# Sending tile 3's stacks ahead of b1, b2 and the norm rows, and taking tile 1's queries ahead of the keys of tiles 2 and 3

## The chip, the cores and the metric

The kernel runs on all eight cores of one Trainium2 chip. Each core takes 8 of the 64 sequences, and no core talks to another. The metric is the device time of the slowest core, in microseconds. A core has TensorE (PE) for matrix products, VectorE (DVE), ScalarE (ACT) and GpSimd (POOL) for the rest, and SyncE (SP), which here issues every DMA.

## What is computed

A decoder layer with three blocks, each followed by a residual sum and a layer norm without weights:

```python
x = _layernorm(x + _L0_attn_ref(x, Wq, Wkv, Wo, bo))          # every key is masked: each token gets the mean value
x = _layernorm(x + _L0_xattn_ref(x, ctx, Wq, bq, ..., Wo, bo)) # 8 heads of 8 channels, over the 256 features as time
x = _layernorm(x + _L0_ffn_ref(x, w1, b1, ln_g, ln_b, w2, b2)) # 256 -> 1024 -> 256, ternary weights, 8-bit activations

# inside the cross attention
q = _apply_rotary(q_emb, split_heads(_proj(x, Wq, bq)))
k = _apply_rotary(k_emb, split_heads(_proj(c, Wk, bk)))
scores = jnp.einsum('bhtc,bhsc->bhts', q, k) / math.sqrt(K_CH)
p_attn = jax.nn.softmax(scores, axis=-1)
out = jnp.einsum('bhts,bhsc->bhtc', p_attn, v)

# inside the feed-forward
h = jax.nn.silu(bitlinear158(x, w1, b1))
h = jax.nn.gelu(h, approximate=False)
h = layer_norm(h, ln_g, ln_b)
return bitlinear158(h, w2, b2)
```

## The kernel before

A core's 8 sequences are four **tiles** of two sequences (128 rows of 256). Each engine runs a list of instructions that is written out by hand; a semaphore wait in front of an instruction holds up everything behind it on that engine. There is no scheduler: the order of the calls in each engine's block is the order on the chip.

For each tile t the front part of the cross attention goes like this:

- PE projects the keys (`project_k`) and, once the first norm of the tile is done, the queries (`project_q`, two matmuls into the bank `misc`).
- DVE rotates them (`rotate_k`, `rotate_q`: two instructions each), GpSimd adds the halves of k and splits k and q into a high and a low 16-bit part (`split_k`, `split_q`; for tile 0 DVE does the queries).
- SP copies the parts into **stacks** (`stack_part`: `k_stack` and `q_stack`, four DMAs each), from which PE makes the scores.
- DVE takes the largest key and query (`largest_k`, `bound_rows`), PE sums them (`sum_bounds`), and DVE's `judge` writes a flag `wild`, by which each tile takes its ordinary or its general path. With these inputs all four take the ordinary one. There are three judgements: tile 0, tile 1, and tiles 2 and 3 together.
- `first_statistics`, GpSimd's `power` (an inverse square root) and `first_norm` make the first norm that `project_q` reads.

PE then runs the attention in **sets**, four to a tile and numbered 0 to 15: `score_set(s)` (8 matmuls, line 713), and `weigh(s)` (16 matmuls, line 730, probabilities times values) one set later. ScalarE takes two exponentials of 128x1024 for each set (line 500). Between the sets `fill` puts other work of PE at fixed places:

```python
if (t, j, late) == (0, 0, False):
    pe.wait_ge(wild_made, 1)
    project_q(1)
if (t, j, late) == (0, 1, True):
    sum_bounds(1)
if (t, j, late) == (0, 2, True):
    pe.wait_ge(wild_made, 2)
    project_q(2)
```

So on PE the order is set 0, `project_q(1)`, set 1, `weigh(0)`, `sum_bounds(1)`, set 2, `weigh(1)`, `project_q(2)`, set 3, `weigh(2)`, `project_q(3)`, set 4. `sum_bounds(1)` waits for DVE's `bound_rows(1)`; `project_q(2)` waits for `judge(1)` (`wild_made` 2) and for `first_norm(2)`.

A tile's scores start when all eight DMAs of its stacks have landed. After set 15 come `up(0)` to `up(3)` (line 793 and 795, the first feed-forward product), `turn_tokens`, and then the hidden part and the second product. `up(0)` reads the nine `b1_rows`; GpSimd's `add_b2(0)` waits for `b2`, with `power2(1)` behind it, whose result DVE's `second_norm(1)` needs; DVE's `centre_hidden(0)` and `hidden_norm(0)` wait for the norm rows `ln_g` and `ln_b`.

Of the kernel before, what the change touches and what calls it, by code (L numbers as in the profile page):

```python
# [28 lines left out]
P = 128  # L29
# [18 lines left out]
PARTS = 3  # L48
# [10 lines left out]
def build(nc, x, ctx_in, attn_w, qk_w, rope, vo_w, bo_attn, w1t, w2t, b1, ln_g, ln_b, b2, out):  # L59
    with ExitStack() as stack:  # L60
# [33 lines left out]
        b1_parts = sb("b1_parts", [P, PARTS, KCH], BF16)  # L94
# [6 lines left out]
        b2_s = sb("b2_s", [P, DIM])  # L101
# [169 lines left out]
        @block.sync  # L271
        def _(sp):
            rest = slice(1, TILES)
            sp.dma_start(x_s[:, 0, :], x[:, 0, :]).then_inc(x_loaded[0], 16)
            def load_attn_w(i):
                sp.dma_start(attn_w_s[:, i, :, :].rearrange("p m n -> p (m n)"),
                             attn_w[:, 2 * DIM * i:2 * DIM * i + 2 * DIM]).then_inc(attn_w_loaded[i], 16)

            load_attn_w(0)
            sp.dma_start(ctx_s[:, 0, :], ctx_in[:, 0, :]).then_inc(ctx_loaded[0], 16)  # L280
            sp.dma_start(qk_w_s[:, :], qk_w).then_inc(qk_w_loaded, 16)
            load_attn_w(1)
            sp.dma_start(bo_row[:, :], bo_attn.partition_broadcast(1)).then_inc(bo_attn_loaded, 16)
            sp.dma_start(rope_s[:, :, :], rope).then_inc(rope_loaded, 16)
            sp.dma_start(vo_w_s[:, :], vo_w).then_inc(vo_w_loaded, 16)
            sp.dma_start(ctx_s[:, rest, :], ctx_in[:, rest, :]).then_inc(ctx_loaded[1], 16)
            sp.dma_start(x_s[:, rest, :], x[:, rest, :]).then_inc(x_loaded[1], 16)
            sp.dma_start(w_raw[:, 0, :], w1t).then_inc(w_loaded[0], 16)

            def stack_part(parts, part, made, t, slots, stack, stacked):  # L290

                sp.wait_ge(made, t + 1)
                for s in range(SLOTS):
                    if slots[s] == part:
                        sp.dma_start(stack[s::SLOTS, :, :], parts[t][:, part, :]).then_inc(stacked[t], 16)

            for t in range(TILES):
                stack_part(k_parts, 0, k_high, t, K_PART, k_stack[t], k_stacked)
                stack_part(k_parts, 1, k_low, t, K_PART, k_stack[t], k_stacked)
                if t == 1:  # L300

                    sp.dma_start(w_raw[:, 1, :], w2t).then_inc(w_loaded[1], 16)
                    sp.dma_start(b1_s[:, :], b1).then_inc(b1_loaded, 16)
                stack_part(q_parts, 0, q_high, t, Q_PART, q_stack[t], q_stacked)
                stack_part(q_parts, 1, q_low, t, Q_PART, q_stack[t], q_stacked)
                if t == 2:
                    for row in range(PARTS * PARTS):
                        if row == 0:
                            sp.wait_ge(b1_split, 2 * PARTS - 1)
                        sp.dma_start(b1_rows[row:row + 1, :], b1_parts[:, row % PARTS, :]).then_inc(b1_spread, 16)  # L310
                    sp.dma_start(b2_s[:, :], b2.partition_broadcast(P)).then_inc(b2_loaded, 16)
                    sp.dma_start(ln_g_s[:, :], ln_g.partition_broadcast(P)).then_inc(ln_g_loaded, 16)
                    sp.dma_start(ln_b_s[:, :], ln_b.partition_broadcast(P)).then_inc(ln_b_loaded, 16)
            for t in range(TILES):
                sp.wait_ge(out_made, t + 1)
                sp.dma_start(out[:, t, :], finished[t][:, :]).then_inc(stored[t], 16)
            for t in range(TILES):
                sp.wait_ge(stored[t], 16)
# [3 lines left out]
        def _(pool):  # L322
# [23 lines left out]
            def split_q(t):  # L346
                pool.wait_ge(q_ready, t + 1)
                nc.gpsimd.tensor_scalar(q_parts[t][:, 0, :], q[t][:, :], 1.0, 0.0, ALU.mult, ALU.add).then_inc(q_high, 1)
                pool.wait_ge(q_high, t + 1)
                nc.gpsimd.tensor_tensor(q_parts[t][:, 1, :], q[t][:, :], q_parts[t][:, 0, :],  # L350
                                        ALU.subtract).then_inc(q_low, 1)
# [45 lines left out]
            def power(t, made, var, rstd, done):  # L397
                after(pool, made, t + 1)
                nc.gpsimd.tensor_tensor(rstd[:, t:t + 1], var[:, t:t + 1], minus_half[:, :], ALU.pow).then_inc(done, 1)  # L399
# [34 lines left out]
            nc.gpsimd.tensor_scalar(eye_b16[:, :], eye_s, 1.0, 0.0, ALU.mult, ALU.add).then_inc(eye_b16_made, 1)  # L434
            split_k(1)
            power(1, var1_made, var1, rstd1, rstd1_made)
            split_k(2)
            split_q(1)
            power(2, var1_made, var1, rstd1, rstd1_made)
            power(3, var1_made, var1, rstd1, rstd1_made)  # L440
            split_k(3)
# [549 lines left out]
        def _(dve):  # L991
# [293 lines left out]
            first_norm(1)  # L1285
            first_sum(2)
            first_sum(3)
            rotate_k(2)
            if_wild(dve, dve_wild, 0, lambda: largest_scores(0), calm)

            largest_k(1)
            rotate_k(3)
            rotate_q(1)
            bound_rows(1)
            first_statistics(2)
            first_statistics(3)
            judge(1)
            first_norm(2)
            first_norm(3)
            rotate_q(2)  # L1300
# [139 lines left out]
```

## Time and profile before

| | before |
|---|---|
| time, median of 3 runs | 117.97 us (117.96 to 119.62) |
| time of the profiled execution | 118.43 us |
| span of its slowest core (core 0) | 116.7 us |
| spans of its eight cores | 108.5 to 116.7 us |
| PE, ACT, DVE, POOL busy on core 0 | 72%, 62%, 62%, 46% |

The time is the span of the slowest core and 1.73 us around it (118.43 - 116.7). No engine is busy all the time, and the cores, which run the same program on data of the same size, differ by 8 us. So what counts is who waits for whom, and on which core.

### The profile page before, as it was taken

The numbers are of one execution on the slowest core, as the hardware profiler recorded it, in microseconds if no ns is written. First come the engines' busy times: TensorE is split into PE (matmuls) and PEld (weight loads), VectorE is DVE, ScalarE is ACT, GpSimd is POOL, SyncE is SP. The second block draws the span as 40 slices with busy tenths as digits, with TensorE's granted clock in tenths as the row PEclk, the third lists the DMA queues.
The fourth block names the chain that finished last, engine by engine and source line by source line (L and its number), as shares of the span: only waits on it lengthen the run. The fifth ranks groups of instructions, "written<-read, shape, count | busy, mean of one in ns | idle before, by whom it ended". The sixth has DMA issues, their size and how long they took to land. (4 is left out here: it accounts for less than half of the span.)

```text
span 116.7 us, 2118 instructions; the slowest of 8 cores (108.5 to 116.7 us)
## 1 busy us (share of the span) xinstructions
PE 84.5 (72%) x704; PEld 53.5 (46%) x704; DVE 72.1 (62%) x216; ACT 72.9 (62%) x110; POOL 53.3 (46%) x110
## 2 busy tenths in 40 slices
PE   4959999986699789797059999987739320588800
PEld 4956898862244454443024533543525210476500
DVE  1010759779959612497205695287959786999880
ACT  5001127859489989979037389649991999769200
POOL 8602269634685395028200074017687238840340
PEclk9996799999679999999855589999996785559975
DMA  3999933239332121048900000000000000000022
GB/s 67 157 202 276 324 146 98 60 93 303 108 99 65 46 28 11 17 149 122 277 20 6 0 0 0 6 0 3 0 0 0 0 0 0 0 0 0 6 89 97
DMA packets 8654, 8.39 MB, mean 72 GB/s; under 512 B 2241, under 2 KB 7362, under 8 KB 8386
## 3 DMA queue, kind: packets, MB, share of 16 engines
q1 hardware_dynamic: 8642, 8.23, 26.7%
q8 instruction: 7, 0.11, 0.4%
q14 instruction: 5, 0.04, 0.2%
HBM read 5.59 MB, written 0.52 MB: 52 GB/s over the span
## 5 line engine op out<-in xcount | busy, mean ns | idle before, releaser
L500 ACT ACTIVATE probs<-score 128x1024 f32<-128x1024 f32 x32 | 31.3, 1039 | 10.4 <-PE score L713 10.3
L730 PE MATMUL pv<-probs,v_cols 128*32 128x256 f32 x256 | 19.7, 431 | 2.3 <-ACT probs L500 1.6
L630 PE MATMUL score<-ones_mean 128*128 128x128 f32 x54 | 11.8, 381 | 1.5 <-DVE mean_block L1268 1.5
L630 PEld LDWEIGHTS score<-ones_mean 128*128 128x128 f32 x54 | 10.9, 288 | 2.6 <-DVE mean_block L1268 1.5
L730 PEld LDWEIGHTS pv<-probs,v_cols 128*32 128x32 f32 x256 | 7.4, 118 | 10.2 <-issue 4.0
L713 PE MATMUL score<-q_stack,k_stack 32*128 32x256 f16 x128 | 7.4, 305 | 5.0 <-DMA q_stack<-q_parts 4.5
L399 POOL TENSOR_TENSOR rstd<-var,minus_half 128x1 f32<-128x1 f32 x8 | 4.6, 572 | 10.3 <-DVE var L1015 10.3
L359 POOL TENSOR_SCALAR u_parts<-u_col 128x3 bf16<-128x3 f32 x4 | 1.1, 285 | 17.8 <-DVE u_col L1179 17.8
L822 PE MATMUL misc<-ternary,shared 128*128 128x256 f16 x16 | 2.9, 345 | 5.4 <-ACT shared L550 5.4
L713 PEld LDWEIGHTS score<-q_stack,k_stack 32*128 32x128 f16 x128 | 2.2, 95 | 9.5 <-DMA k_stack<-k_parts 4.9
L403 POOL TENSOR_TENSOR rstd<-var,minus_half 128x2 f32<-128x2 f32 x4 | 2.8, 704 | 7.5 <-DVE var L1156 7.5
L524 ACT ACTIVATE w_raw<-score,scale 128x1024 f32<-128x1024 f32 x4 | 4.5, 1118 | 2.6 <-PE score L795 2.6
L333 POOL TENSOR_TENSOR x_s<-x_s,bo_attn_s 128x256 f32<-128x256 f32 x4 | 3.0, 782 | 5.7 <-ACT bo_attn_s L567 4.9
L743 PE MATMUL misc<-vo_w_s,o_raw 128*128 128x72 f32 x32 | 5.3, 317 | 0.5 <-DVE y L1148 0.3
L1205 DVE SCALAR_TENSOR_TENSOR w_raw<-hz,rstdh,ln_b_s 128x1024 f32<-128x1024 f32 x4 | 5.1, 1277 | 0.7 <-POOL rstdh L399 0.7
L743 PEld LDWEIGHTS misc<-vo_w_s,o_raw 128*128 128x128 f32 x32 | 4.7, 225 | 1.7 <-ACT o_raw L506 0.8
L1197 DVE SCALAR_TENSOR_TENSOR hz<-w_raw,mean_h,ln_g_s 128x1024 f32<-128x1024 f32 x4 | 5.0, 1282 | 0.6 <-POOL mean_h L381 0.6
L795 PE MATMUL score<-ternary,xq_t 128*128 128x512 f16 x16 | 5.3, 414 | 0.0
L480 ACT COPY v_cols<-score 128x128 f32<-128x128 f32 x8 | 1.8, 280 | 5.6 <-PE score L679 5.6
L1188 DVE TENSOR_SCALAR xq_t<-misc 128x256 f16<-128x256 f16 x2 | 0.6, 292 | 7.4 <-PE misc L778 7.4
L416 POOL TENSOR_SCALAR w_raw<-w_raw,w_inv 128x1024 f32<-128x1024 f32 x4 | 4.4, 1125 | 1.4 <-DVE w_step L1123 1.4
L1208 DVE TENSOR_REDUCE toph<-w_raw 128x1 f32<-128x1024 f32 x4 | 4.9, 1220 | 0.1
(170 smaller groups left out, 211.3 us busy)
## 6 DMA issues: line engine op xcount, KB each, us to landing
w_raw<-w1t SPq DMA_DIRECT2D x1, 1024.0 KB, 10.9
k_stack<-k_parts SPq DMA_DIRECT2D x16, 64.0 KB, 1.9
q_stack<-q_parts SPq DMA_DIRECT2D x16, 64.0 KB, 2.1
w_raw<-w2t SPq DMA_DIRECT2D x1, 1024.0 KB, 5.9
attn_w_s<-attn_w SPq DMA_DIRECT2D x2, 256.0 KB, 5.1
ln_g_s<-ln_g SPq DMA_DIRECT2D x1, 512.0 KB, 7.5
ln_b_s<-ln_b SPq DMA_DIRECT2D x1, 512.0 KB, 8.9
out<-x SPq DMA_DIRECT2D x4, 128.0 KB, 2.5
```

The costliest lines, as they stand in the source:

```text
L399: nc.gpsimd.tensor_tensor(rstd[:, t:t + 1], var[:, t:t + 1], minus_half[:, :], ALU.pow).then_inc(done, 1)
L416: nc.gpsimd.tensor_scalar(raw, raw, w_inv[:, i:i + 1], ROUND32, ALU.mult, ALU.add).then_inc(w_round, 1)
L500: nc.scalar.activation(probs[n % RING][:, :, :], score[n % SCORE_PAIRS][:, :, :], ACT.Exp, scale=SCALE).then_inc(exped, 1)
L524: nc.scalar.activation(hidden[t], pair[:, :, :].rearrange("p a n -> p (a n)"), ACT.Silu, scale=scale1[:, t:t + 1]).then_inc(silu_made, 1)
L630: nc.tensor.matmul(bank[:, 0:P], ones_mean[:, :], ones_mean[:, :], start=True, stop=True)
L713: last = nc.tensor.matmul(bank, k_stack[t][rows, j, keys], q_stack[t][rows, j, :], start=True, stop=True)
L730: last = nc.tensor.matmul(pv[ROWS * i:ROWS * i + ROWS, j // 2, :], v_cols[t][:, half, QUAD * j + i, :], weights, start=(half == 0 and j % ...
L743: last = nc.tensor.matmul(misc[:, at:at + PAIRS // 2 * V_COLS], o_raw[b][:, P * half:P * half + P], used_rows, start=True, stop=True)
L795: last = nc.tensor.matmul(pair[:, half, :], xq_t[t][:, m, :], w1q[:, m, columns], start=False, stop=(m == 1))
L1197: nc.vector.scalar_tensor_tensor(hz[t % 2][:, :], hidden[t], mean_h[:, t:t + 1], ln_g_s[:, :], ALU.subtract, ALU.mult).then_inc(hz_made, 1)
L1205: nc.vector.scalar_tensor_tensor(hy[t], hz[t % 2][:, :], rstdh[:, t:t + 1], ln_b_s[:, :], ALU.mult, ALU.add).then_inc(hy_made, 1)
L1208: nc.vector.tensor_reduce(toph[:, t:t + 1], hy[t], AX.X, ALU.max, apply_absolute_value=True).then_inc(toph_made, 1)
```

## The change

SP issues tile 3's eight stack DMAs before the nine `b1_rows`, `b2`, `ln_g` and `ln_b`. DVE takes `rotate_q(1)` and `bound_rows(1)` ahead of `rotate_k(2)` and `rotate_k(3)`, `judge(1)` ahead of `first_statistics(3)`, and `rotate_k(3)` after it. GpSimd takes `split_q(1)` ahead of `split_k(2)`. No instruction is added or removed.

```diff
                 stack_part(q_parts, 1, q_low, t, Q_PART, q_stack[t], q_stacked)
-                if t == 2:
-                    for row in range(PARTS * PARTS):
...
-                    sp.dma_start(ln_b_s[:, :], ln_b.partition_broadcast(P)).then_inc(ln_b_loaded, 16)
+            for row in range(PARTS * PARTS):
...
+            sp.dma_start(ln_b_s[:, :], ln_b.partition_broadcast(P)).then_inc(ln_b_loaded, 16)
...
             power(1, var1_made, var1, rstd1, rstd1_made)
+            split_q(1)
             split_k(2)
-            split_q(1)
...
             first_sum(3)
-            rotate_k(2)
             if_wild(dve, dve_wild, 0, lambda: largest_scores(0), calm)
 
             largest_k(1)
-            rotate_k(3)
             rotate_q(1)
             bound_rows(1)
+            rotate_k(2)
             first_statistics(2)
+            judge(1)
             first_statistics(3)
-            judge(1)
+            rotate_k(3)
             first_norm(2)
```

SP's queue from tile 2's queries on, before:

```order
L295 DMA q_stack2<-q_parts2 32x4x256 x4
L310 DMA b1_rows<-b1_parts 1x128x8 x9
L311 DMA b2_s<-b2 128x256
L312 DMA ln_g_s<-ln_g 128x1024
L313 DMA ln_b_s<-ln_b 128x1024
L295 DMA k_stack3<-k_parts3 32x4x256 x4
L295 DMA q_stack3<-q_parts3 32x4x256 x4
```

and now:

```order
L295 DMA q_stack2<-q_parts2 32x4x256 x4
L295 DMA k_stack3<-k_parts3 32x4x256 x4
L295 DMA q_stack3<-q_parts3 32x4x256 x4
L309 DMA b1_rows<-b1_parts 1x128x8 x9
L310 DMA b2_s<-b2 128x256
L311 DMA ln_g_s<-ln_g 128x1024
L312 DMA ln_b_s<-ln_b 128x1024
```

The eight stack DMAs of tile 3 have moved past twelve others.

DVE from the largest key of tile 1 to the second judgement, before (`bound_top1` and `wild1` are `judge(1)`, `x12` and `x13` the sums of tiles 2 and 3; `rotate_k(2)`, the pair `k_rot00`, `k_rot10`, stands ahead of the first row):

```order
L1050 TENSOR_REDUCE top_k<-k_full1 128x1
L1033 SCALAR_TENSOR_TENSOR k_rot01<-k_raw3,qk_w_s,rope_s 128x256
L1035 SCALAR_TENSOR_TENSOR k_rot11<-k_raw3,qk_w_s,rope_s 128x256
L1033 SCALAR_TENSOR_TENSOR q_rot0<-misc,qk_w_s,rope_s 128x256
L1068 TENSOR_TENSOR q1<-q_rot0,q_rot1 128x256
L1080 TENSOR_SCALAR bound<-top_q,top_k 128x1
L1009 BN_STATS stats1<-x12 128x6
L1009 BN_STATS stats1<-x13 128x6
L1088 TENSOR_SCALAR wild1<-bound_top1 1x1
```

and now, the same instructions and the two pairs of key rotations:

```order
L1049 TENSOR_REDUCE top_k<-k_full1 128x1
L1032 SCALAR_TENSOR_TENSOR q_rot0<-misc,qk_w_s,rope_s 128x256
L1067 TENSOR_TENSOR q1<-q_rot0,q_rot1 128x256
L1079 TENSOR_SCALAR bound<-top_q,top_k 128x1
L1032 SCALAR_TENSOR_TENSOR k_rot00<-k_raw2,qk_w_s,rope_s 128x256
L1034 SCALAR_TENSOR_TENSOR k_rot10<-k_raw2,qk_w_s,rope_s 128x256
L1008 BN_STATS stats1<-x12 128x6
L1087 TENSOR_SCALAR wild1<-bound_top1 1x1
L1008 BN_STATS stats1<-x13 128x6
L1032 SCALAR_TENSOR_TENSOR k_rot01<-k_raw3,qk_w_s,rope_s 128x256
L1034 SCALAR_TENSOR_TENSOR k_rot11<-k_raw3,qk_w_s,rope_s 128x256
```

Both pairs of key rotations now stand between tile 1's bound and `first_norm(2)`, which follows the last row.

## Rows read from the trace of the kernel before

**Rows 1.** Spans and mean granted TensorE clock of four cores.

```profile
core 0: 116.7 us, clock 0.849
core 3: 113.0 us, clock 0.874
...
core 6: 108.5 us, clock 0.888
core 7: 112.6 us, clock 0.911
```

**Rows 2.** PE of core 0: start, duration, instructions [idle before, releaser].

```profile
59.52 0.62 PE L713 MATMUL score<-q_stack,k_stack 32*128 32x256 f16 x8 [4.47 <-DMA q_stack<-q_parts]
...
71.17 0.39 PE L793 MATMUL score<-b_rows,u_t 9*128 9x512 bf16 x1
```

**Rows 3.** Core 0 by stretches, with PE's granted clock before the last two columns.

```profile
60.00:65.00 5.00, 4.98 (x39) 2.74 (x35) 1.50 (x4) 3.95 (x5) 0.00 (x0) 0.50 0.02 3
```

**Rows 4.** SP's queue of core 0: start, time to issue, what.

```profile
36.24 3.96 SPq L295 DMA_DIRECT2D q_stack<-q_parts  x4
40.25 6.88 SPq L310 DMA_DIRECT2D b_rows<-b_parts  x9
...
49.41 3.99 SPq L295 DMA_DIRECT2D k_stack<-k_parts  x4
53.45 2.61 SPq L295 DMA_DIRECT2D q_stack<-q_parts  x4
```

**Rows 5.** PE of core 6, first set of tile 3 and `up(0)`.

```profile
54.24 0.41 PE L713 MATMUL score<-q_stack,k_stack 32*128 32x256 f16 x8
...
63.02 0.39 PE L793 MATMUL score<-b_rows,u_t 9*128 9x512 bf16 x1
```

**Rows 6.** PE of core 3, first set of tile 3 and `up(0)`.

```profile
57.64 0.41 PE L713 MATMUL score<-q_stack,k_stack 32*128 32x256 f16 x8 [1.38 <-DMA q_stack<-q_parts]
...
66.09 0.39 PE L793 MATMUL score<-b_rows,u_t 9*128 9x512 bf16 x1
```

**Rows 7.** PE of core 7, first set of tile 3.

```profile
57.40 0.41 PE L713 MATMUL score<-q_stack,k_stack 32*128 32x256 f16 x8 [1.50 <-DMA q_stack<-q_parts]
```

**Rows 8.** PE of core 3, `project_q(1)`, `sum_bounds(1)`, `project_q(2)`.

```profile
27.42 1.13 PE L686 MATMUL misc<-tokens,qk_w_s 128*128 128x256 f32 x4
...
32.22 0.20 PE L693 MATMUL misc<-qk_w_s,bound 128*1 128x16 f32 x2 [1.65 <-DVE bound L1080]
...
34.35 1.10 PE L686 MATMUL misc<-tokens,qk_w_s 128*128 128x256 f32 x4 [0.60 <-DVE tokens L1028]
```

**Rows 9.** DVE of core 3, `rotate_k(2)` to `first_norm(2)` and `first_norm(3)`.

```profile
26.78 0.47 DVE L1033 SCALAR_TENSOR_TENSOR k_rot<-k_raw,qk_w_s,rope_s 128x256 f32<-128x256 f32 x1
27.17 0.47 DVE L1035 SCALAR_TENSOR_TENSOR k_rot<-k_raw,qk_w_s,rope_s 128x256 f32<-128x256 f32 x1
...
28.52 0.69 DVE L1033 SCALAR_TENSOR_TENSOR k_rot<-k_raw,qk_w_s,rope_s 128x256 f32<-128x256 f32 x1
29.14 0.89 DVE L1035 SCALAR_TENSOR_TENSOR k_rot<-k_raw,qk_w_s,rope_s 128x256 f32<-128x256 f32 x1
29.95 0.47 DVE L1033 SCALAR_TENSOR_TENSOR q_rot<-misc,qk_w_s,rope_s 128x256 f32<-128x256 f32 x1
...
33.81 1.31 DVE L1028 TENSOR_SCALAR tokens<-x,mv,rstd 128x256 f32<-128x256 f32 x2
```

**Rows 10.** GpSimd of core 3, `power(2)` and the start of `split_k(3)`.

```profile
32.98 0.55 POOL L399 TENSOR_TENSOR rstd<-var,minus_half 128x1 f32<-128x1 f32 x1 [0.47 <-DVE var L1015]
...
34.24 0.73 POOL L337 TENSOR_TENSOR k_full<-k_rot 128x256 f32<-128x256 f32 x1
...
36.19 0.20 POOL L359 TENSOR_SCALAR b_parts<-b_s 128x8 bf16<-128x8 f32 x1
```

**Rows 11.** ACT of core 3: exponentials of set 3.

```profile
35.90 1.96 ACT L500 ACTIVATE probs<-score 128x1024 f32<-128x1024 f32 x2
```

**Rows 12.** Issue to landing of the loads of b1 and b2, core 0.

```profile
DMA to landing us min/median/max: 4.9/5.1/5.4
```

More of the change, by code:

```diff
@@ L305, in _ @@
                 stack_part(q_parts, 1, q_low, t, Q_PART, q_stack[t], q_stacked)
-                if t == 2:
-                    for row in range(PARTS * PARTS):
[L308 to L312, printed above, removed]
-                    sp.dma_start(ln_b_s[:, :], ln_b.partition_broadcast(P)).then_inc(ln_b_loaded, 16)
+            for row in range(PARTS * PARTS):
+                if row == 0:
+                    sp.wait_ge(b1_split, 2 * PARTS - 1)
+                sp.dma_start(b1_rows[row:row + 1, :], b1_parts[:, row % PARTS, :]).then_inc(b1_spread, 16)
+            sp.dma_start(b2_s[:, :], b2.partition_broadcast(P)).then_inc(b2_loaded, 16)
+            sp.dma_start(ln_g_s[:, :], ln_g.partition_broadcast(P)).then_inc(ln_g_loaded, 16)
+            sp.dma_start(ln_b_s[:, :], ln_b.partition_broadcast(P)).then_inc(ln_b_loaded, 16)
             for t in range(TILES):
```

## The prediction

> **What bounds the kernel now.** I read the spans of all cores first, since the metric is the slowest one. They differ by 8 us: core 0 ends at 116.7 us, core 7 at 112.6, core 3 at 113.0, core 6 at 108.5 [rows 1]. So I put the same stretch of several cores side by side. On core 0 PE stands still for 4.47 us before set 12, the first of tile 3, and the releaser is the landing of `q_stack` [rows 2]. SP's queue shows why: tile 2's `q_stack` is issued by 40.2 us, then nine `b1_rows` take 6.88 us, b2 and the norm rows follow, and tile 3's stacks are issued only from 49.41 to 56.06 us [rows 4]. Core 3 has the same wait of 1.38 us, core 7 of 1.50 [rows 6, 7]. Core 6 has none [rows 5], and it is the fastest. Core 6 is thus an example, inside the same execution, of a core whose stacks were in time.
>
> The wait costs more than itself on core 0. Afterwards the granted clock is 0.50, the 1.2 GHz level, and PE is busy for 4.98 of 5 us [rows 3]. From set 12 to `up(0)` core 0 needs 71.17 - 59.52 = 11.65 us, core 3 needs 66.09 - 57.64 = 8.45, and core 6 63.02 - 54.24 = 8.78 [rows 2, 5, 6]. Core 6's is the longer of the last two since its set 12 was early and `weigh(11)` then waited for ScalarE. Without a wait on stacks I therefore take 8.78 from set 12.
>
> **Part one, SP's order.** It removes the wait, provided the eight DMAs land in time. On core 0 they follow at once after 40.2 us. Eight of them took 3.99 and 2.61 us in the old place [rows 4], so they are all issued by 46.9 us. They were the latest stacks to land there, at 59.5 us, which is 3.5 us after the last issue ended at 56.06; even with that, the new ones are there by 50.4 us, and set 12 is due at 59.52 - 4.47 = 55.05. That is 4.6 us of margin. On the data side nothing holds them: `split_q(3)` is behind `split_k(3)` and ends around the time at which tile 2's DMAs are still being issued.
>
> What it saves, core by core, is (old start of `up(0)`) - (old set 12 - wait + 8.78):
>
> - core 0: 71.17 - (55.05 + 8.78) = 7.34, so it would end at 109.4;
> - core 3: 66.09 - (57.64 - 1.38 + 8.78) = 1.05, end 111.95;
> - core 7: its set 12 has the same 8.45 after it as core 3's, so its wait less 0.33: 1.50 - 0.33 = 1.17, end 111.4;
> - core 6: nothing, end 108.5.
>
> So most of core 0's gain is beyond what the metric can show. Core 3, which started everything later and never had much of a wait, becomes the slowest core. From 116.7 the maximum falls to 111.95, by 4.75 us.
>
> **What is moved behind.** Twelve DMAs come later by the time of the eight, 6.6 us at core 0's rates. The `b1_rows` are issued by 46.9 + 6.88 = 53.8 and needed by `up(0)` at 63.8: hidden under tile 3. b2, landing 5.4 us after its issue at most [rows 12], is there at 59.2 on core 0. There GpSimd's `add_b2(0)` would now wait, and behind it stands `power2(1)`, for which DVE's `second_norm(1)` waits, with `hold_weights(1, 0)` and `second_sum(2)` behind that. `second_norm(1)` follows `scale_o(2)`, which PE's `turn_o(2)` releases about 4.2 us after set 12 starts, so at 59.3. Loss at most 1 to 1.5 us on core 0, which has over 2 us in hand against core 3. On core 3 the same sum with that core's later set 12 leaves none. I take nothing. The norm rows are needed by `centre_hidden(0)` and `hidden_norm(0)`, more than 10 us after `up(0)`; nothing.
>
> **Part two, VectorE's and GpSimd's order.** The aim is plain: PE stands 1.65 us before `sum_bounds(1)` waiting for `bound_rows(1)` [rows 8]. I work on core 3, since it sets the end. `project_q(1)` ends at 27.42 + 1.13 = 28.55 [rows 8]; `rotate_q(1)` began at 29.95 because `rotate_k(3)` was ahead [rows 9]. It can now begin at 28.59, 1.36 us earlier, and `sum_bounds(1)` and set 2 move by the same 1.36.
>
> But set 3 waits for something else. In front of `project_q(2)` PE already stands for 0.60 us, released by DVE's `tokens`, which is `first_norm(2)` [rows 8]. What happens to that? Before, between tile 1's bound and `first_norm(2)` DVE had only the two statistics and the judgement. Now both key rotations stand there. The two halves of a `rotate_k` start 0.39 us apart and take 0.47 each when nothing disturbs them [rows 9], and what follows on DVE starts some 0.08 before the second ends as well; 0.79 from start to next start. Two are 1.58 us, against 1.36 gained. So by DVE alone `first_norm(2)` starts at 33.81 - 1.36 + 1.58 = 34.03. GpSimd's side: `power(2)` now stands behind all of `split_k(2)`, which can start only after `rotate_k(2)`, at about 31.65, and takes 36.19 - 34.24 = 1.95 us; then 0.55 for the power [rows 10]. That gives 34.2. The later of the two holds: `first_norm(2)` at 34.2, 0.4 us later than the old 33.81.
>
> Then there is a collision. The halves of `rotate_k(3)` took 0.69 and 0.89 instead of 0.47 us [rows 9] while GpSimd was at the last steps of `split_k(2)`. Now `rotate_k(2)` begins at 30.7 beside the last step of `split_q(1)`. Bounds: nothing, or what the pair lost in the old place, 29.95 - 28.52 - 0.79 = 0.64 us [rows 9], once for each rotation. I take 0.3, since only its first half overlaps. So `project_q(2)` starts 0.7 us later than before (ends 0.4 and 1.7). ScalarE has set 2's exponentials 1.4 us earlier but gains nothing by that: it then waits for set 3, whose exponentials began at 35.90 [rows 11] and begin at 36.6. From there to set 12 ScalarE is nearly without a gap, so the 0.7 us goes through. On core 7, where a slower clock after the wait for the bound already delayed things, I take nothing to 0.9.
>
> The Trainium skill, SBUF - State Buffer, section "SBUF: two separate sides", says that VectorE, in an instruction with two SBUF inputs, and GpSimd, in one that reads SBUF, take a shared port pair as a lock for the whole instruction, and the other fully blocks. The trace agrees in kind (0.89 beside 0.47 us). By that rule the rotation would be held until the split's last step ends at 31.16, 0.44 us, so the forecast would be 0.14 us higher; with no such lock it would be 0.3 us lower.
>
> **The sum.** Core 3: 113.0 - 1.05 + 0.7 = 112.65. Against the profiled 116.7 the slowest core falls by 4.05 us: 118.43 becomes 114.4. The median of the runs shown is 117.97, so I predict 117.97 - 4.05 = 113.9 us.
>
> **The rivals.**
>
> A. Part two gains after all: the 1.36 us reaches the exponentials. Core 3 would end at 110.6, core 7 at about 110.5, time 111.9. For it: the bound is what PE visibly waits longest for. Against: the 0.60 us before `project_q(2)`. Chance 0.12.
>
> B. The clock falls at the new wait. PE's pause moves from the bound (1.65 us) to `project_q(2)`, where it becomes 34.35 + 0.7 - 32.4 (the end of `weigh(1)`, 1.36 earlier than before) = 2.65 us. After 4.47 us of standing still core 0 had the 1.2 GHz level [rows 2, 3]; after 1.38 core 3 went on in 8.45 us for its tile, with no loss [rows 6]. 2.65 is in between. If it falls, `project_q(2)`, 1.10 us at full clock [rows 8], takes another 0.9 to 1 us. Core 3 ends at 113.65, time 114.9. Chance 0.25.
>
> C. The stacks are still late, because something other than their place in the queue holds them: the slowest core keeps its wait, and part two adds its 0.7. Time 118 to 118.7. Against: core 6, and 4.6 us of margin. Chance 0.05.
>
> D. Slower than before: b2. If its landing moves further out, `add_b2(0)` holds `power2(1)`, and DVE stops at `second_norm(1)`. On core 3 there are about 2.6 us from b2's expected landing to that point, and 3.3 more before `turn_tokens(1)`, since that follows `weigh(15)`. So from 5.9 us too late each us costs one, and to pass the old 116.7 it must be 10 us too late: landing 15 us after issue instead of 5.4. Time 118.5 and more. Chance 0.03.
>
> **How the numbers follow.** Forecast 0.55, A 0.12, B 0.25, C 0.05, D 0.03. Within the forecast the time moves with part two's ends (0.4 to 1.7) and with the part after `up(0)`, which took 45.5 us on cores 0 and 6 and 46.9 on core 3 [rows 1, 2, 5, 6]: up to 1.4 us less if core 3 does it like core 0. The range that holds A's upper end, the forecast and B is 111.8 to 115.9. About 2% is what a measurement of this kernel can tell from no change: faster by that is below 115.6. The forecast and A are nearly all below it, B mostly: 0.84. Within 2%: the rest of B, C and a bad tail of the forecast, 0.12. Slower: 0.04.
>
> **What would show it.** Right: no wait on a stack before set 12 on any core; the cores' spans within some 5 us instead of 8, and core 0 no longer last; `sum_bounds(1)` following `weigh(0)` almost at once; a longer wait before `project_q(2)`, on `tokens`, and set 3 later by 0.4 to 1.7 us where the clock stayed up before. Wrong: a wait before set 12 (C), set 3 earlier than before on core 3 (A), a wait of `add_b2(0)` that reaches `second_norm(1)` and then PE (D), or `project_q(2)` at 0.5 of the clock (B). The forecast fails most easily if the slowest core's lateness is not where I read it, at the start, but somewhere behind `up(0)`.

## The result and the profile after

| | before | after |
| --- | --- | --- |
| median of the runs shown | 117.97 us (117.91 to 119.62, 4 runs) | 113.97 us (113.96 to 115.05, 4 runs) |
| ratio after to before | | 0.969, 95% interval 0.964 to 0.975: faster |
| profiled execution | 118.43 us | 115.05 us |
| slowest and fastest core in it | 116.7 (core 0), 108.5 (core 6) | 113.3 (core 7), 109.5 (core 6) |

The medians and the lowest and highest times in this text are over all executions, while ratios and intervals are formed from those counted as fast alone, so a ratio need not be the quotient of two medians.

The spans after are these; they answer to [rows 1]. Core 0 was the slowest and is now in the middle; the spread is 3.8 us, where it was 8.2. I had overlooked one core of before: core 4 ended at 115.7 us, and its wait before set 12 was the longest of all. Seven of the eight cores waited there, all but core 6. PE of core 4 before:

```profile
56.80 0.62 PE L713 MATMUL score<-q_stack,k_stack 32*128 32x256 f16 x8 [5.07 <-DMA q_stack<-q_parts]
```

```profile
core 0: 111.3 us, clock 0.914
...
core 3: 109.7 us, clock 0.886
core 4: 112.7 us, clock 0.884
...
core 6: 109.5 us, clock 0.897
core 7: 113.3 us, clock 0.882
```

**SP's queue.** The next rows are SP's of core 0 in the kernel after, and answer to [rows 4]: start, time to issue, what.

```profile
37.09 3.59 SPq L295 DMA_DIRECT2D q_stack<-q_parts  x4
40.73 2.54 SPq L295 DMA_DIRECT2D k_stack<-k_parts  x4
43.32 2.54 SPq L295 DMA_DIRECT2D q_stack<-q_parts  x4
45.90 6.80 SPq L309 DMA_DIRECT2D b_rows<-b_parts  x9
52.74 0.60 SPq L310 DMA_DIRECT2D b_s<-b  x1
```

Tile 3's stacks are out by 45.86 us, where they were issued from 49.41 to 56.06. PE of core 0 then enters set 12 without a wait, and so does PE on all eight cores (the old ones are in [rows 2, 6, 7]):

```profile
56.30 0.40 PE L712 MATMUL score<-q_stack,k_stack 32*128 32x256 f16 x8
...
65.16 0.39 PE L792 MATMUL score<-b_rows,u_t 9*128 9x512 bf16 x1
```

**Part two.** PE of core 3 after, to be laid beside [rows 8]: `project_q(1)`, `sum_bounds(1)`, set 2, `project_q(2)`, set 3 and the projection behind it.

```profile
24.29 1.13 PE L685 MATMUL misc<-tokens,qk_w_s 128*128 128x256 f32 x4
...
27.74 0.20 PE L692 MATMUL misc<-qk_w_s,bound 128*1 128x16 f32 x2 [0.29 <-DVE bound L1079]
27.87 0.41 PE L712 MATMUL score<-q_stack,k_stack 32*128 32x256 f16 x8
28.21 1.07 PE L729 MATMUL pv<-probs,v_cols 128*32 128x256 f32 x16
32.05 1.10 PE L685 MATMUL misc<-tokens,qk_w_s 128*128 128x256 f32 x4 [2.77 <-DVE tokens L1027]
33.09 0.41 PE L712 MATMUL score<-q_stack,k_stack 32*128 32x256 f16 x8
33.42 1.87 PE L729 MATMUL pv<-probs,v_cols 128*32 128x256 f32 x16
```

The wait for the bound went from 1.65 to 0.29 us, and the one for `first_norm(2)` from 0.60 to 2.77. Behind it sixteen identical matmuls take 1.87 us instead of 1.07. The granted clock of that core, the third column from the right, says why (each row is a stretch of time, its length, and the busy time of PE, its weight loads, VectorE, ScalarE and GpSimd):

```profile
28.00:31.40 3.40, 1.28 (x24) 0.42 (x16) 3.23 (x12) 2.20 (x4) 2.47 (x5) 1.00 0.85 245
31.40:36.00 4.60, 3.95 (x30) 2.09 (x31) 3.74 (x11) 3.78 (x6) 4.00 (x12) 0.73 0.19 54
```

All eight cores have the fall, a little earlier or later. VectorE of core 3 after shows what stands in the gap, beside [rows 9]:

```profile
27.47 0.21 DVE L1079 TENSOR_SCALAR bound<-top_q,top_k 128x1 f32<-128x1 f32 x1
27.60 0.72 DVE L1032 SCALAR_TENSOR_TENSOR k_rot<-k_raw,qk_w_s,rope_s 128x256 f32<-128x256 f32 x1
28.24 0.47 DVE L1034 SCALAR_TENSOR_TENSOR k_rot<-k_raw,qk_w_s,rope_s 128x256 f32<-128x256 f32 x1
...
30.36 0.68 DVE L1032 SCALAR_TENSOR_TENSOR k_rot<-k_raw,qk_w_s,rope_s 128x256 f32<-128x256 f32 x1
30.97 0.47 DVE L1034 SCALAR_TENSOR_TENSOR k_rot<-k_raw,qk_w_s,rope_s 128x256 f32<-128x256 f32 x1
31.49 1.33 DVE L1027 TENSOR_SCALAR tokens<-x,mv,rstd 128x256 f32<-128x256 f32 x2
```

**A table that takes the scatter out.** The cores begin set 0 at anything from 22.6 to 28.1 us, in every kernel, so absolute times of one core say little. I therefore count from each core's own set 0. "Tail" is from `up(0)` to the core's last instruction. Each row below is one profiled execution, and the figures are means of eight cores. The two kernels that ran twice come out alike on another chip: 39.91 and 39.94 us to `up(0)` for the change, 38.59 and 38.81 for part one alone.

| kernel | set 2 | project_q(2) | set 4 | set 12 | up(0) | tail |
| --- | --- | --- | --- | --- | --- | --- |
| before | 5.27 | 7.47 | 11.36 | 31.78 | 41.29 | 46.21 |
| after | 3.92 | 8.10 | 13.08 | 31.05 | 39.91 | 46.42 |
| after, again | 3.92 | 8.11 | 13.11 | 31.07 | 39.94 | 46.08 |
| part one alone | 5.27 | 7.40 | 11.63 | 29.72 | 38.59 | 46.63 |
| part one, again | 5.28 | 7.54 | 11.77 | 29.95 | 38.81 | 45.78 |
| part two alone | 3.92 | 8.10 | 12.90 | 32.84 | 42.12 | 45.98 |
| part one, PE kept busy | 5.27 | 7.27 | 11.17 | 29.14 | 38.01 | 46.88 |
| both, PE kept busy | 3.92 | 8.11 | 11.62 | 29.88 | 38.75 | 46.18 |
| both, `first_norm(2)` mended on DVE alone | 3.92 | 7.92 | 12.87 | 30.87 | 39.74 | 46.41 |
| both, mended on GpSimd alone | 3.92 | 8.46 | 13.45 | 31.42 | 40.29 | 46.56 |
| both, mended on both engines | 3.92 | 6.00 | 11.18 | 30.05 | 38.92 | 46.49 |
| all norms first | 3.92 | 5.92 | 9.80 | 28.71 | 37.58 | 47.16 |
| before, stacks right behind the `b1_rows` | 5.22 | 7.38 | 11.55 | 29.65 | 38.50 | 46.16 |

On the four cores of before whose clock stayed up, `project_q(2)` is at 7.27 and set 4 at 11.14. On the other four the pause of 1.65 us before `sum_bounds(1)` already brought a slower stretch, and set 4 is at 11.50 to 11.65. After, set 4 is at 13.05 to 13.17 on every core. With part one alone the same pause brought the slower stretch on four cores in one execution and on seven in the other, which is most of the 0.2 us between their two rows.

### The profile page after: what moved, and what is told of

It reads as the page before. It is cut to its first block and busy times, and to the rows that moved or that the text cites. A ratio compares the mean times of both kernels' runs of the same rounds, so it can differ in the third digit from the quotient of the medians.

```text
span 113.3 us, 2118 instructions; the slowest of 8 cores (109.5 to 113.3 us)
## 1 busy us (share of the span) xinstructions
PE 81.2 (72%) x704; PEld 51.4 (45%) x704; DVE 72.1 (64%) x216; ACT 73.0 (64%) x110; POOL 53.0 (47%) x110
## 5 line engine op out<-in xcount | busy, mean ns | idle before, releaser
L729 PE MATMUL pv<-probs,v_cols 128*32 128x256 f32 x256 | 18.0, 400 | 2.4 <-ACT probs L499 1.5
L629 PE MATMUL score<-ones_mean 128*128 128x128 f32 x54 | 11.3, 366 | 1.5 <-DVE mean_block L1267 1.5
L629 PEld LDWEIGHTS score<-ones_mean 128*128 128x128 f32 x54 | 10.4, 274 | 3.0 <-DVE mean_block L1267 1.5
L712 PE MATMUL score<-q_stack,k_stack 32*128 32x256 f16 x128 | 6.8, 281 | 0.6 <-issue 0.6
L685 PE MATMUL misc<-tokens,qk_w_s 128*128 128x256 f32 x16 | 4.8, 427 | 2.8 <-DVE tokens L1027 2.8
L685 PEld LDWEIGHTS misc<-tokens,qk_w_s 128*128 128x128 f32 x16 | 2.9, 199 | 4.5 <-issue 4.3
L742 PE MATMUL misc<-vo_w_s,o_raw 128*128 128x72 f32 x32 | 4.4, 280 | 0.7 <-DVE y L1147 0.3
```

What stands on the lines that cost most here:

```text
L629: nc.tensor.matmul(bank[:, 0:P], ones_mean[:, :], ones_mean[:, :], start=True, stop=True)
L685: last = nc.tensor.matmul(misc[:, DIM * i:DIM * i + DIM], w, tokens[t][:, :], start=True, stop=True)
L712: last = nc.tensor.matmul(bank, k_stack[t][rows, j, keys], q_stack[t][rows, j, :], start=True, stop=True)
L729: last = nc.tensor.matmul(pv[ROWS * i:ROWS * i + ROWS, j // 2, :], v_cols[t][:, half, QUAD * j + i, :], weights, start=(half == 0 and j % ...
```

## The experiments

They ran on three chips, on which the kernel before took 120.43, 118.96 and 117.84 us (medians of 11 runs each). So times are compared within a chip, and between chips only the way from set 0.

### Which part gives the time: each alone

The first kernel is the change without the new order of VectorE and GpSimd (this diff, like the others below unless said, is against the kernel after; the GpSimd pair likewise goes back to keys first):

```diff
             first_sum(3)
+            rotate_k(2)
             if_wild(dve, dve_wild, 0, lambda: largest_scores(0), calm)
             largest_k(1)
+            rotate_k(3)
             rotate_q(1)
             bound_rows(1)
-            rotate_k(2)
             first_statistics(2)
-            judge(1)
             first_statistics(3)
-            rotate_k(3)
+            judge(1)
```

> Part one alone: SP's new order, with VectorE and GpSimd in the order of before. Theory (the whole gain is SP's, and the engines' new order takes some of it back): no core waits for a stack before set 12, set 4 starts 11.2 to 11.6 us after set 0 as before, and the time is 1.0 to 1.9 us below that of both parts together (113.97), so 112.1 to 113.0 us. Rival (the engines' new order is free or a gain): 114.0 us or more.

Measured: 114.21 us (112.96 to 114.68, 6 runs) against 120.43; ratio 0.949, interval 0.938 to 0.960. No core waits for a stack, and `up(0)` comes 1.3 us earlier than with both parts. The time itself is above the expected 112.1 to 113.0, on the rival's side; but 113.97 was measured on another chip, so the two kernels are compared in time further down, on one chip.

The second is the other half: before's SP order, after's VectorE and GpSimd.

> Part two alone: VectorE's and GpSimd's new order, with SP's order of before. Theory: what the new order loses between set 0 and set 12 is hidden on the slowest core by its wait for tile 3's stacks, which ends when they land and not when PE is ready, so 117.5 to 118.7 us, the wait before set 12 shorter than 4.5 us on the slowest core. Rival 1 (the new order is a gain of its own): below 117 us. Rival 2 (the loss adds to the wait): 119 to 120 us.

Measured: 120.43 us (117.56 to 122.94, 6 runs) against the same 120.43, above the expected range, as before itself was on this chip. Seven cores wait for a stack; PE of core 3, the slowest there:

```profile
59.81 0.62 PE L713 MATMUL score<-q_stack,k_stack 32*128 32x256 f16 x8 [3.41 <-DMA q_stack<-q_parts]
```

Its wait is shorter than 4.5 us, as expected. So the gain is SP's order alone. Part two by itself shows none, though with a scatter of 5 us the time would not show a gain or loss of 1 us.

### Which of the twelve DMAs made the stacks late

The kernel before, with tile 3's stacks put between the `b1_rows` and b2:

```diff
                 if t == 2:
                     for row in range(PARTS * PARTS):
                         ...
                         sp.dma_start(b1_rows[row:row + 1, :], ...)
-                    sp.dma_start(b2_s[:, :], b2.partition_broadcast(P))...
-                    sp.dma_start(ln_g_s[:, :], ln_g.partition_broadcast(P))...
-                    sp.dma_start(ln_b_s[:, :], ln_b.partition_broadcast(P))...
+            sp.dma_start(b2_s[:, :], b2.partition_broadcast(P))...
+            sp.dma_start(ln_g_s[:, :], ln_g.partition_broadcast(P))...
+            sp.dma_start(ln_b_s[:, :], ln_b.partition_broadcast(P))...
```

> The kernel before, with tile 3's stacks issued between the nine b1_rows and b2, so that only b2 and the norm rows are moved behind them. Theory (the wait before set 12 came from both: 5.6 to 6.9 us for issuing b1_rows, and the norm rows' traffic on top): the stacks are issued by 51 to 52.5 us on a core that starts like core 0 and land some 2 us later, so no wait or one below 0.5 us on every core. Rival 1 (b1_rows alone make the wait): a wait of 1 to 4 us stays on several cores. Rival 2 (only the norm rows' traffic makes it): no wait anywhere, with over 1.5 us between the landing and set 12.

Measured: 113.93 us in the one execution, and no wait before set 12 on any core. SP of core 0:

```profile
38.79 5.75 SPq L310 DMA_DIRECT2D b_rows<-b_parts  x9
44.59 3.04 SPq L295 DMA_DIRECT2D k_stack<-k_parts  x4
47.67 2.54 SPq L295 DMA_DIRECT2D q_stack<-q_parts  x4
```

The nine `b1_rows` alone are thus bearable, but with little to spare: the last stack is issued by 50.21 us, lands about 3 us later at most, and set 12 starts at 53.8. From the end of the last issue to set 12 there are 1.5 us on core 6 and 3.0 to 4.1 on the others. In the kernel before, b2 (128 KB) and the two norm rows (512 KB each) came on top. Their issue took 2.2 us (47.17 to 49.41 on core 0), and landings were slower behind them: the longest of a key stack on core 0 was 7.7 us, here it is 3.1, and after the change 2.6.

### Is it the clock? PE kept busy through the waits

Both parts, with 9 matmuls of ones put into PE's pause, 18 instructions and 2.27 us in the trace; they compute nothing that is used:

```diff
                 if (t, j, late) == (0, 2, True):
+                    warm_up(9, score[0][:, 0, :])
                     pe.wait_ge(wild_made, 2)
                     project_q(2)
```

> Both parts, and 9 matmuls of 128x128 on constants into a free bank ahead of project_q(2), so that PE is not still during the wait for first_norm(2). It leaves nothing out. Theory (of the 1.0 to 1.9 us that part two loses about 0.8 is first_norm(2) being later and the rest is the lower clock that follows the wait): granted clock 1.0 in the 4 us after project_q(2), set 4 starts about 12.0 us after set 0 instead of 13.07, time 113.0 us, 1 us below both parts. Rival (the lower clock costs nothing since ScalarE sets the pace): set 4 no earlier, or earlier but the same time, 114.0 us.

Measured: 114.68 us (113.46 to 115.57, 7 runs), ratio 0.951. PE of core 3:

```profile
30.82 2.27 PE L629 MATMUL score<-ones_mean 128*128 128x128 f32 x18
33.67 1.10 PE L685 MATMUL misc<-tokens,qk_w_s 128*128 128x256 f32 x4 [0.57 <-DVE tokens L1028]
34.71 0.41 PE L712 MATMUL score<-q_stack,k_stack 32*128 32x256 f16 x8
35.04 1.07 PE L729 MATMUL pv<-probs,v_cols 128*32 128x256 f32 x16
```

`project_q(2)` starts as late as before the edit, but what follows runs at full clock, and `up(0)` comes at 38.75 instead of 39.91 us: on the way to `up(0)`, 1.16 us is the price of the fallen clock. The time is not the expected 113.0 but on the rival's side. Both parts without fillers did not run on this chip, so what the fillers give in time was not measured.

Part one alone got the same medicine, 6 matmuls (12 in the trace) ahead of `sum_bounds(1)`, where it has its pause of 1.65 us:

```diff
                 if (t, j, late) == (0, 1, True):
+                    warm_up(6, score[1][:, 0, :])
                     sum_bounds(1)
```

> Part one alone, and 6 matmuls of 128x128 on constants into a free bank ahead of sum_bounds(1), in PE's wait of 1.65 us for tile 1's bound. Theory (the lower clock after that wait is what makes up(0) come 38.7 to 39.8 us after set 0 on four cores and 38.0 on the others): set 4 11.15 us and up(0) 38.0 us after set 0 on all eight cores, the time 0.5 us below part one alone. Rival (the clock falls at another place, or ScalarE sets the pace anyhow): no change in the mean from set 0 to up(0), 38.6.

PE of core 0 of that kernel:

```profile
27.58 1.60 PE L629 MATMUL score<-ones_mean 128*128 128x128 f32 x12
29.30 0.20 PE L692 MATMUL misc<-qk_w_s,bound 128*1 128x16 f32 x2
...
31.43 1.10 PE L685 MATMUL misc<-tokens,qk_w_s 128*128 128x256 f32 x4 [0.60 <-DVE tokens L1028]
```

`up(0)` is at 37.97 to 37.99 us on seven cores and at 38.20 on the eighth. Now part two can be priced with the clock up on both sides: 38.75 - 38.01 = 0.74 us. Without the fillers it is 39.91 - 38.59 = 1.3, or 39.94 - 38.81 = 1.1 on the second chip.

The change and part one alone were run again beside it, on the same chip:

> Both parts once more, on the same chip as the three others of this call, so that the cost of part two can be read in the time. Theory (part two loses 1.3 us of PE's way from set 0 to up(0), 39.9 us against 38.6): 114.0 to 115.5 us, 1 to 1.5 us above part one alone as the earlier call had it on another chip. Rival (the cores' different starts hide it in the slowest core's time): within 0.5 us of part one alone.

> Part one alone once more, beside both parts on the same chip. Theory: 1 to 1.5 us below both parts. Rival: within 0.5 us.

| kernel, chip with before at 118.96 | median of 6 | lowest and highest | mean span of the 8 cores: all 6 executions (lowest and highest execution) | the profiled one |
| --- | --- | --- | --- | --- |
| both parts | 115.13 | 112.95, 115.30 | 111.2 (110.3, 111.9) | 111.6 |
| part one alone | 113.80 | 112.87, 114.89 | 109.5 (109.2, 110.0) | 109.7 |
| part one, PE kept busy | 113.34 | 112.63, 113.81 | 109.6 (109.3, 110.0) | 110.0 |

The ranges of the times overlap, since a time is that of the slowest of eight cores, and their starts scatter by 3 us and their tails by as much. The mean span of the eight cores is steadier, and it settles one of two questions. Part two costs 1.7 us of it, and every execution of both parts lies above every one of part one alone. Keeping PE busy in part one's pause gives nothing by the end, 109.6 against 109.5, although `up(0)` came 0.6 to 0.8 us earlier: in the profiled executions the tail is longer by 0.25 and 1.1 than in the two of part one alone. So I would keep part one alone; the 0.46 us between the two medians is within their scatter.

### What holds first_norm(2)

First VectorE alone, both norms ahead of the second key rotation:

```diff
             first_statistics(3)
-            rotate_k(3)
             first_norm(2)
             first_norm(3)
+            rotate_k(3)
```

> Both parts, with VectorE taking first_norm(2) and first_norm(3) ahead of rotate_k(3), and GpSimd as in both parts. Theory (first_norm(2) is then held by GpSimd, whose power(2) stands behind split_k(2)): project_q(2) starts 7.6 to 8.0 us after set 0 instead of 8.10, so it gains 0.1 to 0.5 us. Rival (VectorE's two key rotations alone held it): 7.2 to 7.3 us.

Measured: `project_q(2)` at 7.92 instead of 8.10. Of 1.1 us that one rotation takes out, 0.18 arrives, because now GpSimd is late (VectorE, then GpSimd, of core 2):

```profile
33.10 0.93 DVE L1027 TENSOR_SCALAR tokens<-x,mv,rstd 128x256 f32<-128x256 f32 x2 [0.87 <-POOL rstd L398]
```

```profile
32.52 1.07 POOL L398 TENSOR_TENSOR rstd<-var,minus_half 128x1 f32<-128x1 f32 x2
```

Then GpSimd alone, `power(2)` ahead of `split_k(2)`:

```diff
             split_q(1)
-            split_k(2)
             power(2, var1_made, var1, rstd1, rstd1_made)
+            split_k(2)
```

> Both parts, with GpSimd taking power(2) ahead of split_k(2), and VectorE as in both parts. Theory (VectorE's two key rotations stand ahead of first_norm(2) in any case): project_q(2) starts 7.8 to 8.1 us after set 0. Rival (GpSimd's order alone held it): 7.3 us or less.

Measured: worse, `project_q(2)` at 8.46, outside what either theory gave. The split now runs beside the second rotation and the norm, and both suffer. VectorE of core 2:

```profile
32.07 0.70 DVE L1032 SCALAR_TENSOR_TENSOR k_rot<-k_raw,qk_w_s,rope_s 128x256 f32<-128x256 f32 x1
32.69 0.61 DVE L1034 SCALAR_TENSOR_TENSOR k_rot<-k_raw,qk_w_s,rope_s 128x256 f32<-128x256 f32 x1
33.22 0.76 DVE L1027 TENSOR_SCALAR tokens<-x,mv,rstd 128x256 f32<-128x256 f32 x1
```

0.70, 0.61 and 0.76, where undisturbed the halves take 0.47 and a norm 0.41. GpSimd of core 2 beside them:

```profile
31.76 0.73 POOL L336 TENSOR_TENSOR k_full<-k_rot 128x256 f32<-128x256 f32 x1
32.57 0.46 POOL L339 TENSOR_SCALAR k_parts<-k_full 128x256 f16<-128x256 f32 x1
33.11 0.72 POOL L342 TENSOR_TENSOR k_parts<-k_full,k_parts 128x256 f16<-128x256 f32 x1
```

Its three steps end at 32.49, 33.03 and 33.83, and VectorE's at 32.77, 33.30 and 33.98: each half 0.27 to 0.28 us behind GpSimd's step, the norm 0.15.

Both together (VectorE: statistics(2), judge(1), `rotate_k(2)`, `first_norm(2)`, then tile 3's; GpSimd as in the last one), and w2t, the load of the second feed-forward weights, issued before tile 1's key stacks, since ScalarE had waited 1.05 us for it on core 3 after the change:

> Both parts, mended: VectorE takes first_statistics(2), judge(1), rotate_k(2) and first_norm(2) in this order after tile 1's bound, and first_statistics(3) and rotate_k(3) behind them; GpSimd takes power(2) ahead of split_k(2); SP issues w2t ahead of tile 1's key stacks, since ScalarE's sum of its absolute values otherwise waits for it. Theory (set 3 was held by first_norm(2), then by w2t's landing): set 2 3.9, project_q(2) 6.0, set 3 7.1, set 4 10.1 to 10.6 and up(0) 37.0 to 37.5 us after set 0, time 1 to 1.5 us below part one alone. Rival (a third thing holds set 3 or set 4, or w2t's earlier transfer delays the stacks): up(0) 38 us or more after set 0.

`project_q(2)` is at 6.00 on all cores, 2.1 us earlier than in the change, and up to set 4 the clock stays up. Yet set 4 comes at 11.18 and `up(0)` at 38.92, as the rival had it, since the next projection now waits for the queries' rotation, which stands behind tile 3's keys and norm. PE of core 1:

```profile
31.36 1.10 PE L685 MATMUL misc<-tokens,qk_w_s 128*128 128x256 f32 x4 [0.68 <-DVE tokens L1027]
...
35.47 1.13 PE L685 MATMUL misc<-tokens,qk_w_s 128*128 128x256 f32 x4 [1.31 <-DVE q_rot L1034]
```

The time was 114.43 us (112.73 to 115.63, 6 runs), between part one alone and both parts on that chip; five cores were at `up(0)` by 38.3 to 38.4 and three by 39.9. On those three the clock fell in tile 1, behind waits that are short each (1.31 us, and 0.57 to 0.66 before the next `sum_bounds`). PE of core 1, sixteen matmuls that take 1.07 us on core 0:

```profile
41.76 1.93 PE L729 MATMUL pv<-probs,v_cols 128*32 128x256 f32 x16
```

### Two attempts at a better order

The first puts tile 2's statistics ahead of the branch and its norm right behind the bound; GpSimd takes `power(2)` before `split_q(1)`:

```diff
             first_sum(3)
+            first_statistics(2)
             if_wild(dve, dve_wild, 0, lambda: largest_scores(0), calm)
             ...
             bound_rows(1)
+            first_norm(2)
             rotate_k(2)
-            first_statistics(2)
             judge(1)
             first_statistics(3)
-            rotate_k(3)
-            first_norm(2)
             first_norm(3)
+            rotate_k(3)
```

> Both parts, with the first norm of tile 2 taken ahead of the key rotations too: VectorE takes first_statistics(2) before the branch of tile 0 and first_norm(2) straight after bound_rows(1), GpSimd takes power(2) ahead of split_q(1). Theory (what delayed set 3 is only the place of first_norm(2)): no wait before project_q(2), set 3 starts 6.3 to 7.0 us after set 0 (before 8.3, both parts 9.1 to 9.6), clock 1.0 there, and then ScalarE or the landing of w2t sets the pace: 111.4 to 112.6 us. Rival (something else holds set 3 or the exponentials behind it by as much): 113.0 us or more.

Measured: 114.43 us (113.65 to 116.20, 6 runs), ratio 0.951, `up(0)` at 38.82. Set 3 came at 7.2 to 9.0, later than I had expected, and the time is on the rival's side. VectorE of core 0 shows what I had not counted:

```profile
24.94 0.42 DVE L1049 TENSOR_REDUCE top_k<-k_full 128x1 f32<-128x256 f32 x1 [1.49 <-issue]
```

The stretch before `largest_k(1)`, where VectorE reads its branch, had 0.33 us of idle time in the kernel before and 0.98 in the one after. Here it is 1.49, so the bound is late again (set 2 at 4.70 to 4.97) and on five cores `project_q(2)` already runs at a fallen clock, 1.48 to 2.04 us long instead of 1.10 to 1.13.

The second has, behind tile 1's bound, the norms of both tiles first, then keys 2, queries 2, keys 3, with GpSimd's powers ahead of its splits and w2t early:

```diff
             bound_rows(1)
-            rotate_k(2)
             first_statistics(2)
             judge(1)
             first_statistics(3)
-            rotate_k(3)
             first_norm(2)
             first_norm(3)
+            rotate_k(2)
             rotate_q(2)
+            rotate_k(3)
```

> Both parts, mended further: after tile 1's bound VectorE takes first_statistics(2), judge(1), first_statistics(3), first_norm(2), first_norm(3), rotate_k(2), rotate_q(2), rotate_k(3); GpSimd takes split_q(1), power(2), power(3) and only then the splits of the keys; w2t is issued ahead of tile 1's key stacks. Theory (in the earlier mended version project_q(3) waited for rotate_q(2), which stood behind rotate_k(3)): project_q(2) 6.0, set 3 7.1, set 4 9.8 to 10.1, up(0) 36.6 to 37.2 us after set 0, time 112.0 to 112.8 us if the cores start as before. Rival (what is gained by set 4 is lost again in tile 1, where judge(2) and total_weights have their places): up(0) 38 us or more.

Measured: 113.85 us (112.90 to 117.04, 6 runs) against 117.84, ratio 0.976, interval 0.964 to 0.987, which leaves open whether it is faster than before by 2%. The way to `up(0)` is the shortest of all, 37.57 to 37.60 us on all eight cores, 2.3 less than the change's. It is not the 36.6 to 37.2 that I had expected: in tile 1 PE waits 0.94 us for `q_rot` and 0.63 for `w_step`. Nor does the time show it: the tails were 46.5 to 48.8 us, and the slowest core had 48.76. Here the prediction's D comes true in part. b2 lands no earlier than in the change, but the work that needs it has moved ahead, and `second_norm(1)` waits for `power2(1)` on all eight cores, 0.34 to 4.07 us. VectorE of core 7, the slowest:

```profile
62.29 0.41 DVE L1161 TENSOR_SCALAR tokens<-y,mv,rstd 128x256 f32<-128x256 f32 x1 [2.99 <-POOL rstd L402]
```

On the two cores with the longest waits, 2 and 7, ScalarE's copy of the output rows (`o_rows`) comes 8.1 to 8.2 us after `up(0)`, where it is at 6.3 to 6.4 on the cores whose wait was below 2 us and at 6.6 on core 6 with 2.44. So b2's new place costs the slowest core here about 1.8 us. Whether this order beats part one alone is open, since the two were on different chips.

## Why the prediction was right, and where it was not

113.9 was forecast and 113.97 measured. The direction, the cause of the gain and its main term held, but the closeness is luck: part two cost more than forecast, the slowest core was another one and began earlier, and the profiled execution stood further above the median than that of before. These three cancel.

**The wait before set 12: right.** It is gone on all cores. From set 12 to `up(0)` the cores need 8.86 us on average; I had 8.78. Core 0 ends at 111.3, where I had 109.4; its way to `up(0)` was 1.15 us longer, mostly by part two, which I had left out on that core, its tail 0.61 longer and its start 0.18 later. Core 4, which I had left out, gained by the same edit: its way to `up(0)` went from 46.35 to 39.90 us.

**What was moved behind: right here, with a thin margin.** GpSimd and VectorE of core 0 after:

```profile
57.73 0.72 POOL L409 TENSOR_TENSOR tokens<-tokens,b_s 128x256 f32<-128x256 f32 x1 [1.67 <-DMA b_s<-b]
58.42 1.23 POOL L402 TENSOR_TENSOR rstd<-var,minus_half 128x2 f32<-128x2 f32 x1
```

```profile
60.94 0.40 DVE L1161 TENSOR_SCALAR tokens<-y,mv,rstd 128x256 f32<-128x256 f32 x1
```

`add_b2(0)` does wait 1.67 us for b2, `power2(1)` ends at 59.65, and `second_norm(1)` starts at 60.94 without a wait. On the other seven cores it starts without a wait too; in the second execution of the change one core waited 0.33 us. Part two's lateness gives some of this room: with part one alone it waited on three cores in one execution and on one in the other, up to 1.04 us, which did not reach PE, and in the order with all norms first it did reach PE, as shown above. So D did not happen in the change, but b2 costs nothing only while set 12 is late enough.

**first_norm(2): right in kind and nearly in size.** `project_q(2)` is at 8.10 where a full-clock core of before had it at 7.27: 0.83 later, 0.7 forecast. With the clock kept, 0.74 us arrives at `up(0)`. Which engine held it was not as I had it: I took GpSimd's `power(2)` (34.2) as the later side, and it was VectorE, whose norm follows its rotation at once, without a wait. Its own side is my 0.22 (34.03 against 33.81), two collisions, and about 0.15 of small gaps. The rotation beside `split_q(1)` took 0.72 instead of 0.47, and the second collision, which I had left out, 0.68: 0.25 and 0.21 us against my 0.3 for both. GpSimd's two steps on core 3 after:

```profile
27.37 0.67 POOL L349 TENSOR_TENSOR q_parts<-q,q_parts 128x256 f16<-128x256 f32 x1
...
30.10 0.67 POOL L342 TENSOR_TENSOR k_parts<-k_full,k_parts 128x256 f16<-128x256 f32 x1
```

They end at 28.04 and 30.77, and the halves of the rotations beside them, begun at 27.60 and 30.36, at 28.32 and 31.04. By the section "SBUF: two separate sides" of the Trainium skill's SBUF - State Buffer, as I had read it, the half could not begin its work before 28.04 and would end at 28.51; it ends 0.19 us sooner. It was my reading that was off, not the full block: both halves end 0.27 to 0.28 us behind GpSimd's step, as in the rows of the GpSimd experiment above, and so does the second half of `rotate_k(3)` in [rows 9], whose 0.89 us end at 30.03 where GpSimd's step ended at 29.75. Of an undisturbed 0.47 us only the last 0.28 come after the block, and 0.19 have passed beside it. So a collision with a split costs the time from VectorE's start to GpSimd's end, less 0.19. GpSimd's two powers (30.72 to 31.97) did not block: the second half of the rotation, at 30.97, took 0.47 beside them.

**The clock: missed.** The term that was mis-sized is the 0.7 for part two, as I chose it for the likeliest case, with the clock left at full speed. My rival B, with a chance of 0.25, said that the pause of 2.65 us before `project_q(2)` would bring the 1.2 GHz level and cost about 0.95. The pause is 2.77, the clock fell to 0.50 on all eight cores, and the filler matmuls show the cost as 1.16. The rows from which I took the odds were core 0's, 4.47 us and a fall, and core 3's, 1.38 and none. I had a nearer one in hand, and used it for core 7 alone: the 1.65 us before `sum_bounds(1)`, after which four of eight cores of before ran slower. A pause of 2.65 on an engine where 1.65 does it half of the time should have made B the likeliest case. Together with the 0.74 part two costs 1.9 us on a core whose clock was up before (set 12 at 31.05, where core 1 of before, its stack wait of 2.10 taken off, would have had it at 29.18), and 1.0 on core 6, where it had already fallen and no stack was late (30.02, [rows 5]).

**Which core sets the end: missed, and this hid part of the other miss.** I worked on core 3, which began set 0 at 27.08. In the execution after, it began at 23.96; the latest was core 7, at 26.51. The slowest core's end, term by term:

| | set 0 | way to up(0) | tail | end |
| --- | --- | --- | --- | --- |
| forecast (core 3) | 27.08 | 39.01 - 1.05 + 0.70 = 38.66 | 46.91 | 112.65 |
| measured (core 7) | 26.51 | 39.90 | 46.89 | 113.30 |

The way was 1.24 us longer than forecast, the start 0.57 earlier. The profiled execution is then 0.65 us over the forecast, 115.05 against 114.4; the other runs lie 1.1 us below it, where the profiled one of before stood 0.46 above the median, and this closes the rest. That the slowest core would be a late starter, and not the one that had waited, held.

**Rivals A and C.** No core whose clock had been up had set 3 earlier, and none had a stack late.

**What stays open.** Tails of 44.9 to 48.8 us behind the same instructions keep 1 to 2 us of way from showing clearly in the time. Part of this is the clock again. On every core of before and after PE pauses for 2.6 us some 15 us after `up(0)`, waiting for GpSimd's `u_parts`, and on some the clock falls right behind it, on others later. The 4.5 us behind that pause, on core 3 and on core 6 of before:

```profile
81.29:85.79 4.50, 4.46 (x13) 1.88 (x14) 3.82 (x5) 1.06 (x2) 3.17 (x5) 0.50 0.00 0
78.22:82.72 4.50, 4.32 (x19) 2.72 (x19) 3.97 (x5) 2.50 (x3) 3.02 (x5) 0.79 0.00 0
```

The pair of matmuls of `up` takes 1.03 us on core 3 and 0.60 on core 6, and ScalarE's next step begins 19.6 and 18.1 us after `up(0)`: 1.5 us between two cores. In part one with PE kept busy seven of eight cores are at 19.3 to 19.6 there, which is where some of what it had gained goes. Why some cores fall sooner, the rest of the tails and the scatter of the starts stay open.

## What to carry to other kernels

When an instruction is moved ahead, list what now stands in front of the next one that another engine waits for, on both engines that feed it: here the wait moved from the bound to the norm and grew, and neither VectorE nor GpSimd could be mended alone. On a queue that issues in order, loads needed late belong behind transfers needed soon, and a load in front can cost a transfer twice, by its own issue (2.2 us here) and by a slower landing (7.7 us where 3.1 was the longest). Then watch what the moved load itself holds: b2 was free in the slower orders and cost about 1.8 us in the fastest. Price a change from a mark that every core passes, not from the start of the launch, but follow the gain to the end of the kernel: 0.6 to 0.8 us at `up(0)` was gone there. And before taking a pause of PE as harmless look for the shortest pause in the trace after which any core ran slower.

## What the runs showed that I had not expected

- After the same pause of 1.65 us some cores keep the full clock and some fall to half, in one execution; after 2.77 us all fell in both executions of the change, and seven of eight with part two alone, where core 7 kept it. Matmuls of 1.60 and 2.27 us put into the pauses kept it up on all cores on the way to set 4, and the matmuls behind them started no later.
- VectorE's idle time at its branch is not fixed: 0.33, 0.98 and 1.49 us in three orders. I have no cause for it.
- Stack transfers, 64 KB each and from SBUF to SBUF, landed in 1.9 to 2.0 us (median) on core 0 after; before, with b2 (128 KB) and two broadcasts of 512 KB in front, the median was the same and the longest took 7.7.
